# Where the weight transfers are issued, when the last group's sums are made, and fourteen extra matmuls

**Profiler page.** How to read it: one execution, slowest core, us unless ns; L and a number is a source line. 1 busy time by engine, 2 the same in 40 slices (tenths; PEclk the granted TensorE clock), 3 DMA queues, 4 the chain that set the end, 5 groups by cost and what they waited for, 6 DMA issues and landing times.

```text
span 875.3 us, 17060 instructions
## 1 busy us (share of the span) xinstructions
PE 742.7 (85%) x5600; PEld 714.0 (82%) x5600; DVE 652.5 (75%) x1578; ACT 488.4 (56%) x861; POOL 519.9 (59%) x712
## 2 busy tenths in 40 slices
PE   0002685999899999999999999999999999999864
PEld 0002585999899999999999999999999999999653
DVE  5204964777689888888889797979798889675753
ACT  0004334435576757576666666666666666666653
POOL 3142454567547677776858585858685837344443
PEclk9999997999999999999999999999999999999996
DMA  9998896767776869686868778786879431211001
GB/s 246 222 239 159 201 185 143 149 134 156 145 148 148 149 151 179 144 186 143 175 150 174 164 160 169 158 168 153 176 159 182 98 78 59 56 40 27 27 21 38
DMA packets 66713, 123.85 MB, mean 141 GB/s; under 512 B 15824, under 2 KB 29844, under 8 KB 66660
## 3 DMA queue, kind: packets, MB, share of 16 engines
q0 software_dynamic: 17280, 54.20, 37.2%
q1 hardware_dynamic: 37120, 46.45, 18.9%
q10 hardware_dynamic: 12260, 22.54, 9.6%
HBM read 110.45 MB, written 10.08 MB: 138 GB/s over the span
## 4 chain that ended last, share of the span: by engine, by line
PE 65%; DVE 11%; DMA 9%; ACTq 5%; issue 5%; ACT 2%; SPq 2%; POOL 1%; POOLq 0%; DVEq 0%
PE ps L2303 15%; PE ps L2360 12%; PE ps L2197 5%; PE ps L2201 5%; PE ps L2198 5%; PE ps L2200 4%; PE ps L2199 4%; DVE xm L1701 4%; ACTq L963 4%; PE ps L2394 4%; PE ps L2213 3%; DMA xs<-in_x_dram 2%; DMA alpha_scratch<-al 2%; PE ps L2383 2%; PE ps L2384 2%
## 5 line engine op out<-in xcount | busy, mean ns | idle before, releaser
L634 POOL TENSOR_TENSOR hs<-hs,sz 128x548 f32<-128x548 f32 x96 | 135.6, 1438 | 117.5 <-DVE hs L1681 85.3
L2197 PE MATMUL ps<-xh,win_h 128*128 128x274 f32 x416 | 133.9, 322 | 45.9 <-DVE y L1512 30.0
L2303 PE MATMUL ps<-wout,y 128*112 128x192 f32 x960 | 166.8, 326 | 0.0
L1132 ACT ACTIVATE sg<-ps,biasp,sfp 128x560 bf16<-128x560 f32 x192 | 146.7, 816 | 27.7 <-PE ps L2384 27.6
L2303 PEld LDWEIGHTS ps<-wout,y 128*112 128x112 f32 x960 | 153.6, 177 | 0.3
L1681 DVE TENSOR_TENSOR_SCAN hs<-alb,ps 128x274 f32<-128x274 f32 x192 | 132.2, 711 | 27.0 <-DMA alb<-alpha_scratch 13.9
L626 POOL DMA_DIRECT2D xs<-in_x_dram x135 | 116.7, 955 | 59.5 <-DMA xs<-in_x_dram 47.0
L2197 PEld LDWEIGHTS ps<-xh,win_h 128*128 128x128 f32 x416 | 79.7, 192 | 51.7 <-issue 31.6
L2200 PE MATMUL ps<-xh,win_s 128*128 128x274 f32 x416 | 121.7, 293 | 0.0
L2198 PE MATMUL ps<-xl,win_h 128*128 128x274 f32 x416 | 121.6, 292 | 0.0
L2199 PE MATMUL ps<-xh,win_l 128*128 128x274 f32 x416 | 121.4, 292 | 0.0
(11 more groups left out here) (193 smaller groups left out, 1500.0 us busy)
## 6 DMA issues: line engine op xcount, KB each, us to landing
xs<-in_x_dram POOLq DMA_DIRECT2D x135, 392.0 KB, 7.4
alb<-alpha_scratch SPq DMA_DIRECT2D x96, 274.0 KB, 3.9
xs<-in_x_dram ACTq DMA_DIRECT2D x45, 392.0 KB, 3.8
alpha_scratch<-al SPq DMA_DIRECT2D x16, 205.5 KB, 5.1
out_dram<-ot SPq DMA_DIRECT2D x16, 168.0 KB
lat<-lat SPq DMA_DIRECT2D x16, 140.0 KB, 4.4
out_dram<-ot SPq DMA_DIRECT2D x16, 84.0 KB
out_dram<-ot SPq DMA_DIRECT2D x16, 74.2 KB
```

The source lines that it names most:

```text
L634: tt(hs[j % 2][:, :], hs[j % 2][:, :], sz[j % 2][:, :], ALU.mult).then_inc(gate_done[j // 2], 1)
L1132: i = a(sg[:, j % 3, k, :].rearrange("p (b n) -> p b n", b=2), ps[:, HID[j]:HID[j] + 2, 0:WH], ACT.Sign, scale=sfp[:, k, j:j + 1], bias=bi ...
L2197: mm(dst, w_h[:, m], hi[:, 0, cols], start=True, stop=False)
L2303: i = mm(tile_out(OUT, t), y[:, j, t * TT:(t + 1) * TT], wout[:, j, :], start=j == 0, stop=j == CT - 1)
```

**Timings so far.**

- time, median of 3 runs: 878.98 us (878.62 to 885.51)
- profiled execution, time / span: 876.95 / 875.3 us
- PE busy: 742.7 us, 85% of the span
- VectorE, GpSimd, ScalarE busy: 652.5, 519.9, 488.4 us
- TensorE clock granted, mean: 0.983
- DMA over the span: 123.85 MB, 141 GB/s

**Reference program.**

```python
pooled = x.reshape(B, 12, 14, 16, 14, 16).sum(axis=(3, 5))
h = concatenate([einsum('bcij,ce->bije', pooled, cw).reshape(B, 196, 192), txt], axis=1)
xn = rms_norm(layernorm(h), rms1)                       # 32 x 273 x 192
u, z, dt = split(xn @ W_in, [768, 1536])
alpha = exp(-softplus(dt + dt_bias))
hs = scan(alpha, u)                                     # along the 273 tokens
y = scaled_tanh(hs * silu(z))
x1 = layernorm(h) + ls1 * (y @ W_out)
x2 = rms_norm(x1, rms2)
lat, logits = scaled_tanh(x2 @ W_down), x2 @ W_router * 2
w = top-2 softmax of logits over 8 experts
h = h + x1 + ls2 * (einsum('blr,erc,ble->blc', lat, G, w) @ W_up)
s = sign(layernorm(h) + mfc1)
a = prelu(s @ (sf1 * sign(w1 - mean(w1))).T + b1)
out = h + sign(a) @ (sf2 * sign(w2 - mean(w2))).T + b2
```

**Change tried.** The 24 transfers of `weight_parts` are issued by SyncE, behind its copies of group 0's pooled values, and no longer by ScalarE; both these and the W_in transfers wait for those copies. For group 15 the three sums are made chunk by chunk, each chunk over the five tiles in five banks of their own, and VectorE adds all five tiles in one instruction; the last residual is added on VectorE and no longer on GpSimd. `keep_busy` makes 8 and 6 matmuls whose results nobody reads. Eight of the bank places change, and with them waits and the order of work on all engines in `head` and `tail`; the loop changes by three waits.

```diff
-    EMB, OUT, MIX, FFN = (6, 0), (0, 5), (4, 1), (6, 4)
-    LAT, LGT, WTR, SGT = 2, 4, 2, 0
+    EMB, OUT, MIX, FFN = (6, 1), (0, 4), (4, 1), (6, 5)
+    OUT_LATE, MIX_LATE, FFN_LATE = 0, 0, 1
+    LAT, LGT, WTR, SGT = 2, 5, 2, 0
-    U = [[3, 6], [7, 2], [3, 2], [3, 3], [7, 4], [1, 5]]
+    U = [[3, 6], [7, 2], [3, 2], [3, 7], [6, 4], [1, 5]]
-    W1T, W2T, GT, GWM = 2, 2, 4, 4
+    W1T, W2T, GT, GWM = 2, 4, 0, 0
...
# SyncE
+            def load_weights(st, d, part):
+
+                if st.first(d):
+                    if part == 0:
+                        sp.wait_ge(pT_in, 64)
+                    for dst, src in weight_parts[6 * part:6 * part + 6]:
+                        sp.dma_start(dst, src, allow_slow_non_contiguous=True).then_inc(w_dma, 16)
...
                 tokens_out(at[0], 0)
+                load_weights(at[0], 0, 0)
+                load_weights(at[0], 0, 1)
+                load_weights(at[0], 0, 2)
+                load_weights(at[0], 0, 3)
                 decay_out(at[0], 0)
...
# ScalarE, load_w_in
-                    act.wait_ge(x_in[XTILES - 1], 16)
+                    act.wait_ge(pT_in, 64)
...
-                    if part == 0:
-                        act.wait_ge(x_last[XQ - 2], 16)
-                    for dst, src in weight_parts[6 * part:6 * part + 6]:
-                        act.dma_start(dst, src, allow_slow_non_contiguous=True).then_inc(w_dma, 16)
...
                 load_w_in(at[0], 0)
+                token_high(at[0], 0)
                 load(at[1], 0, 0)
                 load(at[1], 0, 1)
                 load(at[2], 0, 0)
                 load(at[1], 0, 2)
-                load_weights(at[0], 0, 0)
                 load(at[2], 0, 1)
                 load(at[2], 0, 2)
-                token_high(at[0], 0)
-                load_weights(at[0], 0, 1)
-                load_weights(at[0], 0, 2)
-                load_weights(at[0], 0, 3)
+                split_high(at[0], 0)
                 high1(at[0], 0)
-                split_high(at[0], 0)
...
# VectorE
+            def mixture_out_late(st, d):
+
+                if st.has(d):
+                    dve.wait_ge(g_done, st.count(d, 2))
+                    dve.wait_ge(s01_done, st.count(d))
+                    dve.wait_ge(s8_done, st.count(d - 1))
+                    dve.wait_ge(hb_done, st.count(d - 1))
+                    tt(h1[:, :, :], ps[0:TT, MIX_LATE:MIX_LATE + NT, 0:D], s01[st.slot(d)][:, :, :],
+                       ALU.add).then_inc(h1_done, 2)
+
+            def result_late(st, d):
+
+                if st.has(d):
+                    dve.wait_ge(f2_done, st.count(d, 2))
+                    dve.wait_ge(hb_done, st.count(d))
+                    dve.wait_ge(stored, st.count(d - 1, 80))
+                    tt(ot[:, :, :], ps[0:TT, FFN_LATE:FFN_LATE + NT, 0:D],
+                       sf2r[:, :].unsqueeze(1).broadcast_to([TT, NT, D]), ALU.mult).then_inc(f2e_done, 2)
+                    dve.wait_ge(f2e_done, st.count(d, 2))
+                    tt(ot[:, :, :], ot[:, :, :], hb[:, :, :], ALU.add).then_inc(ot_done, 1)
...
# TensorE (out_proj_late and mixture_late have the same form)
+            def ffn_out_late(st, d, j):
+
+                if st.has(d):
+                    pe.wait_ge(q_done[j // 2], st.pair(d, j))
+                    for t in range(NT):
+                        i = mm(ps[0:TT, FFN_LATE + t, 0:D], q[:, j, t * TT:(t + 1) * TT], w2s[:, j, :], start=j == 0,
+                               stop=j == FT - 1)
+                    if j == FT - 1:
+                        i.then_inc(f2_done, 2)
...
+            def keep_busy(bank, count):
+
+                for i in range(count):
+                    mm(ps[:, bank, 0:D], ident[:, :], wout[:, i % CT, :], start=True, stop=True)
...
-                mixture(at[15], 0, 0)
-                mixture(at[15], 0, 1)
-                mixture(at[15], 0, 2)
-                pe.wait_ge(lw_done[0], at[15].count(0))
+                mixture_late(at[15], 0, 0)
+                mixture_late(at[15], 0, 1)
+                mixture_late(at[15], 0, 2)
+                mixture_late(at[15], 0, 3)
+                pe.wait_ge(h1_done, at[15].count(0, 2))
                 hidden(at[14], 0, 3)
-                mixture(at[15], 0, 3)
-                pe.wait_ge(sg_done[0], at[14].pair(0, 1))
-                mixture(at[15], 0, 4)
...
                 pe.wait_ge(sg_done[2], at[14].pair(0, 5))
+                keep_busy(FFN[0], 8)
                 ffn_out(at[14], 0, 0)
...
                 hidden(at[15], 0, 5)
-                pe.wait_ge(sg_done[2], at[15].pair(0, 5))
-                ffn_out(at[15], 0, 0)
-                ffn_out(at[15], 0, 1)
-                ffn_out(at[15], 0, 2)
-                ffn_out(at[15], 0, 3)
+                pe.wait_ge(sg_done[0], at[15].pair(0, 1))
+                pe.wait_ge(sg_done[1], at[15].pair(0, 3))
                 pe.wait_ge(sg_done[2], at[15].pair(0, 4))
-                ffn_out(at[15], 0, 4)
+                keep_busy(FFN_LATE, 6)
+                ffn_out_late(at[15], 0, 0)
+                ffn_out_late(at[15], 0, 1)
+                ffn_out_late(at[15], 0, 2)
+                ffn_out_late(at[15], 0, 3)
+                ffn_out_late(at[15], 0, 4)
+                ffn_out_late(at[15], 0, 5)
```

More of the change, by code:

```diff
@@ L1190, in head @@
                 high1(at[2], 0)
+                load(at[5], 0, 0)
                 tanh_gate(at[1], 0, 4)
-                lat_tanh(at[0], 0)
-                load(at[5], 0, 0)
                 tanh_gate(at[1], 0, 5)
@@ L1236, in head @@
                 normed2(at[2], 0)
+                tanh_gate(at[3], 0, 1)
                 hidden_sign(at[0], 0, 2, 0)
-                tanh_gate(at[3], 0, 1)
+                high2(at[2], 0)
                 hidden_sign(at[0], 0, 2, 1)
-                high2(at[2], 0)
                 tanh_gate(at[3], 0, 2)
+                load(at[6], 0, 2)
                 silu(at[3], 0, 3)
@@ L1307, in tail @@
                 token_high(at[13], 0)
-                load(at[15], 0, 1)
+                silu(at[12], 0, 2)
                 tanh_gate(at[12], 0, 0)
-                silu(at[12], 0, 2)
-                load(at[15], 0, 2)
                 hidden_sign(at[9], 0, 1, 0)
@@ L1314, in tail @@
                 normed2(at[11], 0)
+                hidden_sign(at[9], 0, 2, 0)
+                hidden_sign(at[9], 0, 2, 1)
                 tanh_gate(at[12], 0, 1)
                 high2(at[11], 0)
-                hidden_sign(at[9], 0, 2, 0)
-                hidden_sign(at[9], 0, 2, 1)
+                load(at[15], 0, 1)
                 tanh_gate(at[12], 0, 2)
+                silu(at[12], 0, 3)
                 hidden_sign(at[9], 0, 3, 0)
-                silu(at[12], 0, 3)
+                load(at[15], 0, 2)
                 hidden_sign(at[9], 0, 3, 1)
@@ L1805, in head @@
                 ffn_stats(at[0], 0)
+                scan(at[0], 0, 0, 0)
                 pool_rows(at[1], 0, 0)
@@ L2065, in tail @@
                 attention_out(at[13], 0, 0)
+                scan(at[14], 0, 0, 0)
                 scaled_out(at[10], 0, 0)
-                scan(at[14], 0, 0, 0)
                 attention_out(at[13], 0, 1)
@@ L2110, in tail @@
                 scan(at[15], 0, 0, 1)
-                scan(at[15], 0, 1, 0)
                 weigh(at[13], 0, 0)
                 weigh(at[13], 0, 1)
+                scan(at[15], 0, 1, 0)
                 scan(at[15], 0, 1, 1)
@@ L2306, in out_proj, with out_proj_late, mixture_late @@
                         i.then_inc(wo_done, 1)
+            def out_proj_late(st, d, j):
+                if st.has(d):
+                    pe.wait_ge(y_done[j // 2], st.pair(d, j))
+                    for t in range(NT):
+                        i = mm(ps[0:TT, OUT_LATE + t, 0:D], y[:, j, t * TT:(t + 1) * TT], wout[:, j, :], start=j == 0,
+                               stop=j == CT - 1)
+                    if j == CT - 1:
+                        i.then_inc(wo_done, 2)
+            def mixture_late(st, d, k):
+                if st.has(d):
+                    pe.wait_ge(lw_done[k], st.count(d))
+                    for t in range(NT):
+                        i = mm(ps[0:TT, MIX_LATE + t, 0:D], lw[:, k, t * TT:(t + 1) * TT], gw[:, k, :], start=k == 0,
+                               stop=k == ET - 1)
+                    if k == ET - 1:
+                        i.then_inc(g_done, 2)
+            def ffn_out_late(st, d, j):
+                if st.has(d):
+                    pe.wait_ge(q_done[j // 2], st.pair(d, j))
+                    for t in range(NT):
+                        i = mm(ps[0:TT, FFN_LATE + t, 0:D], q[:, j, t * TT:(t + 1) * TT], w2s[:, j, :], start=j == 0,
+                               stop=j == FT - 1)
+                    if j == FT - 1:
+                        i.then_inc(f2_done, 2)
             def norm2_transposes(st, d):
@@ L2432, in head @@
                 embed(at[1], 0, 3)
+                pe.wait_ge(scan_done[2], at[0].pair(0, 0))
+                u_tile(at[0], 0, 3, 0)
```

(90 more changed lines are left out.)

720 lines of the change are left out of this document (342 added, 378 removed).

**Estimate beforehand.** TensorE was taken to bound the middle, with gains where it waits at both ends: 879 - 1 (middle) - 8 (weights) - 5 (mixture sum) - 3 (last sum) - 1 (clock) + 3 (order, longer additions) = 864 us, range 854 to 873 us.

**Effect.** Slower: a run takes 1.5% more time than it did.

The changed kernel took 892.3 us (median of 4 runs, 891.48 to 894.18), the kernel before 882.25 us beside it (4 runs, 878.62 to 891.71). The ratio is 1.015, with a 95% interval of 1.0111 to 1.0188: slower by 1.5%, where 864 us had been forecast. The quotient of the two medians is 1.011, a difference of 10.05 us. The changed kernel was measured beside the kernel before only here. In the later runs the kernel before had medians of 882.34 us (31 runs) and 882.73 us (13 runs), close enough to 882.25 us to set later kernels against 892.3 us. Its single later runs lay between 875.49 and 887.37 us, apart from one slow run of 888.62 us, so a difference of one or two microseconds between two profiled executions means nothing here.

The account below looks back on a forecast made before the run.

Parts of the forecast that it names:

- plus 3 for the order and the longer additions: Whole kernel: 3 us added for reordering, longer additions, and 14 matmuls and added waits that can be in the way.
- 5 and 3 for the sums: At the end: 5 us less from the mixture's sum and about 3 us less from the last sum, made chunk by chunk.
- 1 for the clock: At the end: the clock of 0.83 may rise with the extra matmuls, which fill waits; 1 us less.
- That TensorE bounds the middle, and no order there returns anything: 180 to 700 us: TensorE busy 511.65 of 520 us, so at most about 8 us can return; 1 us counted.
- That the last weight lands 8 us earlier: At the start: issued from SyncE, on a queue no image load shares, the last weight lands 8 us earlier.
- this shift reaches the end, since TensorE works without gaps afterwards: From the start onwards: the 8 us won on the weights carry through to the kernel's end.
- Chunk by chunk most of them run while the last weighed rows are made: Mixture's sum at the end: of 40 matmuls (6.73 us) ten remain in the chain, about 1.7 us; 5 us less.
- The last sum, sized at 3 us: At the end: 24 matmuls show 3.62 us; five behind the last chunk take 0.8 us, about 3 us less.
- the 14 matmuls ... can be in the way: At the end: extra matmuls and added waits may obstruct ScalarE and VectorE's chain; counted within the 3 us added.
- The rival: At the start: weights land after 85 us and hold up decay rows on SyncE, costing 10 us; 881 us; slower 0.05.

**Why the prediction was wrong.**

**The main cause.** The changed kernel was 10.05 us slower (892.3 against 882.25 us) because it lost more in three places than the earlier weights gave back. Fourteen matmuls that nobody reads stand on the path at the end; a scan that waits for its data was put ahead of three pooling sums that were ready; and behind the loop two orders on SyncE and GpSimd made a decay row late. With the matmuls taken out alone the kernel was 7.4 us faster, with the scan behind the pooling alone 5.5 us, with the two orders behind the loop put back alone 3.7 us, and with all three edits 14.2 us: 878.06 us, ratio 0.9961 (0.9927 to 0.9996) to the kernel before.

**The step that failed most: "plus 3 for the order and the longer additions".** This one term was to pay for the reordering, the added waits and the 14 matmuls. The three edits, which take back the place of the scan, the two orders behind the loop and the matmuls, are worth 14.2 us. Of the 18 us that the other terms promised (1 for the middle, 8 for the weights, 5 and 3 for the sums that the last group makes chunk by chunk, 1 for the clock) 4.7 us are left when these losses are gone (878.06 against 882.73 us), and the place of issue alone gives 5.6 us in the kernel before. So these sums gave about nothing, as the stretch from ScalarE's first decay instruction of group 15, the last group, to the end shows: 122.46 us before, 122.58 us without the extra matmuls.

**That TensorE bounds the middle, and no order there returns anything: right.** From the decay of group 5 to that of group 13 the kernels take 363.28 and 363.41 us.

**That the last weight lands 8 us earlier: right, and sized too low.** VectorE had waited for it until 82.97 us; in the changed kernel it read the weights at 66.19 us without a wait, at least 16.8 us earlier. SyncE's queue does carry image loads, those of group 0, but it has issued the last of them by 7.3 us. With the place of issue changed alone in the kernel before the time fell from 882.34 to 876.69 us; with it changed back alone in the changed kernel, behind all loads, it rose from 892.3 to 910.58 us. The page DMA: Bandwidth & Descriptors of the Trainium skill, section Issuing engines are not separate DMA queues, says that starting transfers from several engines saves only the issuing time, which is usually small against the transfer. That it is issuing time that is saved agrees with the traces. One issue is small here too, 1.6 us in the mean against 4.3 to 23.8 us from issue to landing, but they add up: 24 issues held ScalarE for 39.0 us when they were put back there.

**"this shift reaches the end, since TensorE works without gaps afterwards": true of the issues alone, 5.6 of the 8 us, and false beside the new order.** The end of the wait for weights moved, but it was followed by waits that the old order had hidden. Group 0's decay came 15.4 us earlier and group 1's 8.7 us later. The scan was placed ahead of group 1's pooling, so VectorE waited 14.1 us for decay rows, ScalarE 20.0 us for VectorE, TensorE 17.3 us for ScalarE. Summed over 3 us windows up to group 5's decay, TensorE is idle 103.9 us in the kernel before and 103.6 us in the changed one, so the idle time that was saved at the front came back whole. What was added to it is the clock: busy time times the missing share of the clock gives 4.4 us before and 10.7 us after, in the same windows. The difference, 6.3 us, is about the 5.1 us by which group 5 is late; the sum is worked out from the granted clocks and not isolated by a run, and two other kernels with the same start give 102.3 and 10.2 us, 105.7 and 8.1 us, so it is good to 2 or 3 us. That a long wait is followed by work at half the clock is what TensorE: Matmul & The Clock Gate of the Trainium skill says in its section Loop structure matters more than you think; the trace agrees, with the clock at 0.71 from 90 to 100 us and 0.64 from 100 to 110 us, where it was 1.00 before. With the pooling first the idle time fell to 97.9 us and the time by 5.5 us.

**The first groups behind the loop: missed altogether.** No wait there stands in the forecast. One stretch cost 5.3 us in the trace: a decay row that took 9.79 us instead of 6.38 us, a TensorE wait of 3.3 us, and 5 us at a clock of 0.52. With the copy of the latents put back behind the first decay row, and one image load of group 15 ahead of two gates, the stretch is 46.65 us long instead of 50.90 us, and the kernel took 888.55 us.

**"Chunk by chunk most of them run while the last weighed rows are made": wrong, and the kernel's own waits said so.** A wait for `lw_done[3]`, the last of these rows, stands ahead of the first chunk, since the sums now use the banks out of which VectorE reads them. TensorE and then ScalarE in the changed kernel:

```profile
847.79 6.72 PE L2349 MATMUL ps<-gw,lw 128*112 128x192 f32 x40 [0.25 <-DVE lw L1781]
```

```profile
856.52 4.36 ACT L1136 ACTIVATE sg<-ps,biasp,sfp 128x560 bf16<-128x560 f32 x6 [7.41 <-PE ps L2440]
```

All 40 matmuls start at 847.79 us, when the last row is done (847.54 us), and take 6.72 us; they took 6.73 us in the chain before. The expected 5 us are 0. The banks have a second price: group 14's last three hidden chunks, which had run between and right behind these matmuls, now wait until VectorE has added the mixture, and ScalarE stands idle for 7.41 us. From the first of the 40 matmuls to ScalarE's copy of group 15's signs (`sT`) the kernel without the extra matmuls takes 16.54 us, the kernel before 15.09 us.

**The last sum, sized at 3 us: right in direction.** Before, and then in the kernel without the extra matmuls:

```profile
863.28 0.45 DVE L1779 TENSOR_TENSOR q<-sg 128x560 bf16<-128x560 bf16 x1 [0.97 <-ACT sg L1132]
867.52 0.96 DVE L1790 TENSOR_TENSOR ot<-ps,sf2r 112x768 f32<-112x768 f32 x1 [3.79 <-PE ps L2394]
```

```profile
873.59 0.45 DVE L1808 TENSOR_TENSOR q<-sg 128x560 bf16<-128x560 bf16 x1 [0.97 <-ACT sg L1136]
876.61 1.16 DVE L1716 TENSOR_TENSOR ot<-ps,sf2r 112x960 f32<-112x960 f32 x1 [2.56 <-PE ps L2359]
```

VectorE can start on the sum 2.57 us after the last chunk (874.04 to 876.61 us), against 3.79 us (863.73 to 867.52 us), so 1.2 us less. It is not more because a wait again stands ahead of the first chunk: ScalarE, which makes the signs of the hidden values (`sg`), still reads banks that the sum is to use. Another 1.2 us come from the last residual, which VectorE adds in 1.16 us and GpSimd had added in 2.20 us: from the last chunk to the end it is 9.16 us instead of 11.57 us.

**"the 14 matmuls ... can be in the way": right in kind, and too small.** They fill waits only if they stand ahead of the instruction that waits. They stand behind it, so they lengthen the path: they hold TensorE for 4.31 and 3.47 us. Part of that comes back, as the sums behind them run faster; from group 15's decay to the end they cost 4.5 us, and the kernel without them was 7.4 us faster. The forecast had 3 us for these, all reordering and the longer additions, and 1 us back for the clock. The clock from 860 to 890 us is 0.85 with them and 0.81 without, in windows that do not hold the same work.

**The rival.** The slower side had a chance of 0.05, and was named with 881 us by weights that land late and decay rows held up behind them on SyncE. The weights landed early. The rows were late indeed: 17.9 us from group 0's decay rows leaving to the first scan (70.40 to 88.25 us), against 9.2 us before (85.76 to 94.96 us), with the DMA engines at a share of 0.96 over these 17.9 us and 0.69 over the 9.2 us. But the issuing of weights had ended at 54.46 us, long before these rows at 70.40 us, and taking the weights off SyncE made the kernel 18.3 us slower. With the scan behind the pooling the rows were as late (first scan at 90.93 us) and the kernel was 5.5 us faster, so it was the order on VectorE and ScalarE that made the others wait for them.

**What to carry to other kernels.**

Where every engine has one fixed order, an operation that waits holds up all that stands behind it; before an operation is moved ahead, ask which ready work it will now block, and follow that through loads that only wait for a buffer. Read the waits ahead of a split sum before counting on an overlap: if the first chunk waits for what the last chunk needs, the split gives nothing. Matmuls meant to keep the clock up can fill a wait only if they stand ahead of it and end before it does; behind it they are plain work on the path. (No run here placed them ahead of the wait.) Give each part of a reordering its own term in a sum: one term of 3 us hid three losses of 14.2 us together.

**What the runs showed of the hardware.**

- The same 24 transfers, of 0.2 to 576 KB, held SyncE for 28.8 us (25.67 to 54.46 us) and ScalarE for 39.0 us (43.32 to 82.35 us); single issues took from 0.43 to 9.17 us.
- Two transfers with 96 values of 4 bytes each took 12.26 us until SyncE might go on, with the DMA engines at 1.02 (205 to 215 us) and 0.63 (215 to 225 us); a decay row of 274 KB takes 3.9 us in the median.
- A TensorE wait of 3.3 us was followed by 5 us at 0.52 of the clock.
- The kernel before, with nothing changed in it, took from 875.49 to 885.60 us in 30 of 31 later executions, and 888.62 us in the other.
